# Gated delta rule on one core: 64x64 images for the triangular blocks, key weights put into the masked decays, and another order of the work

## What was changed

L and A of a pair are put into one tile, `both`. GpSimd multiplies the masked decays by the key weights (`weigh_decay`), and VectorE multiplies a whole bank of products (512 columns) by them in one instruction, where it had three. With the weights in A, u is no longer scaled: ScalarE copies it, and also copies the first chunk's output rows; the weights enter `k_rest` through a small `rest_weight`. LT is sent to DRAM as full 64x64 images (two DMAs in place of eight), and the 16x16 blocks are read from the image (four DMAs in place of one); the inverses go back by four DMAs in place of one into an image whose other blocks are zero, and come in by two in place of eight. VectorE does the substitution ahead of the convolution taps, and TensorE makes the last products before the state update. `weigh_key` is moved ahead of `decay_k`.

```diff
+        rest_weight = sb("rest_weight", [P, 2, NT])
         k_rest = sb("k_rest", [P, 2, B, P])
         v_tok = sb("v_tok", [P, 2, NT, P])
         g_tri = sb("g_tri", [P, NG, B, P])
         decay = sb("decay", [P, NG, B, P])
         decay_incl = sb("decay_incl", [P, NG, B, P])
-        LT = sb("LT", [P, 2, NG, B, P])
-        AT = sb("AT", [P, 2, NG, B, P])
+        both = sb("both", [P, 2, NG, B, 2, P])
+        AT, LT = both[:, :, :, :, 0], both[:, :, :, :, 1]
...
                 def send_blocks(n, par):
                     if n > 0:
-                        sp.wait_ge(small_L_loaded, n * 16)
-                    sp.wait_ge(LT_done, (n + 1) * NG * B)
-                    for blk in range(NBLK):
-                        rows = slice(blk * BLK, (blk + 1) * BLK)
-                        sp.dma_start(blocks_L[blk].rearrange("x j i -> j x i"),
-                                     LT[rows, par, :, :, rows].rearrange("p q b t -> p (q b) t"))\
-                            .then_inc(blocks_out, 16)
-                    sp.wait_ge(blocks_out, (n + 1) * NBLK * 16)
+                        sp.wait_ge(small_L_loaded, n * PER * 16)
+                    sp.wait_ge(both_done, (n + 1) * 2 * NG)
+                    for h, half in enumerate(HALVES):
+                        sp.dma_start(image_L[h].rearrange("x j i -> j x i"),
+                                     LT[half, par, :, :, half].rearrange("p q b t -> p (q b) t"))\
+                            .then_inc(image_L_out, 16)
+                    sp.wait_ge(image_L_out, (n + 1) * 2 * 16)
                     if n > 0:
                         sp.wait_ge(small_done, n * SMALL_STEPS)
-                    sp.dma_start(small_L[:, :, :], blocks_L.rearrange("k x j i -> (k x) j i"))\
-                        .then_inc(small_L_loaded, 16)
+                    for blk in range(PER):
+                        rows, part = slice(blk * BLK, (blk + 1) * BLK), slice(32 * blk, 32 * (blk + 1))
+                        sp.dma_start(small_L[part, :, :], image_L[:, :, rows, rows].rearrange("h x j i -> (h x) j i"))\
+                            .then_inc(small_L_loaded, 16)
                 def fetch_blocks(n):
                     sp.wait_ge(small_done, (n + 1) * SMALL_STEPS)
                     if n > 0:
-                        sp.wait_ge(TB_loaded, n * NBLK * 16)
+                        sp.wait_ge(TB_loaded, n * 2 * 16)
+                    for blk in range(PER):
+                        rows, part = slice(blk * BLK, (blk + 1) * BLK), slice(32 * blk, 32 * (blk + 1))
+                        sp.dma_start(image_T[:, :, rows, rows].rearrange("h x j i -> (h x) j i"), small_T[part, :, :])\
+                            .then_inc(small_T_out, 16)
+                    sp.wait_ge(small_T_out, (n + 1) * PER * 16)
+                    if n > 0:
                         sp.wait_ge(TT_done, ((n - 1) * NL + 1) * NG)
-                    sp.dma_start(blocks_T.rearrange("k x j i -> (k x) j i"), small_T[:, :, :])\
-                        .then_inc(small_T_out, 16)
-                    sp.wait_ge(small_T_out, (n + 1) * 16)
-                    for blk in range(NBLK):
-                        rows = slice(blk * BLK, (blk + 1) * BLK)
-                        c0 = blk * BLK % D
-                        sp.dma_start(TB[rows, :, :, c0:c0 + BLK].rearrange("p q b t -> p (q b) t"),
-                                     blocks_T[blk].rearrange("x j i -> j x i")).then_inc(TB_loaded, 16)
+                    for h, half in enumerate(HALVES):
+                        sp.dma_start(TB[half, :, :, :].rearrange("p q b t -> p (q b) t"),
+                                     image_T[h].rearrange("x j i -> j x i")).then_inc(TB_loaded, 16)
+                sp.dma_start(image_T.rearrange("h x j i -> (h x j i)").rearrange("(p n) -> p n", p=P),
+                             I_["zeros"][:, 0:2 * NG * B * D * D // P]).then_inc(image_zero, 16)
...
                     next_products(2)
+                    next_products(3)
                     update_state(p, par)
                     for hd in range(2):
                         out_rows(p, par, hd)
-                    next_products(3)
                     read_state(p, par)
...
+                def copy_u(p, q):
+                    act.wait_ge(u_in_psum, p * NG + q + 1)
+                    nc.scalar.copy(u[:, q], G[q][:, :, 0:D]).then_inc(u_done, 1)
...
                     for hd in range(2):
+                        copy_u(p, hd)
+                    for hd in range(2):
                         rows = slice(hd * D, (hd + 1) * D)
                         act.wait_ge(state_in_psum, p * 2 + hd + 1)
                         nc.scalar.copy(state[rows, :, :], G[2 + hd][rows, :, 0:D]).then_inc(state_done, 1)
+                    for hd in range(2):
+                        act.wait_ge(o_in_psum, p * NG + hd + 1)
+                        nc.scalar.copy(o_tok[:, 0:NT:2, hd * D:(hd + 1) * D], G[hd][:, :, 0:D])\
+                            .then_inc(o_first_done, 1)
...
+                    for hd in range(2):
+                        copy_u(p, 2 + hd)
...
-                    left = rest[:, bass.ds(2 * p, 2), 4 * m:4 * m + 4:2].rearrange("p h b -> p b h")
+                    dve.wait_ge(rest_weight_done, p + 1)
+                    left = rest_weight[:, :, 4 * m:4 * m + 4:2].rearrange("p h b -> p b h")
...
+                    dve.wait_ge(k_weight_done, p + 1)
+                    nc.vector.tensor_tensor(rest_weight[:, :, :], k_weight[:, par, :, :],
+                                            rest[:, bass.ds(2 * p, 2), :], ALU.mult).then_inc(rest_weight_done, 1)
...
-                def weigh_kk(p, par, m, hd):
-                    ch, pairb = m // 2, m % 2
-                    q = 2 * ch + hd
+                def weigh(p, par, m):
+                    pairb = m % 2
                     dve.wait_ge(kk_in_psum, p * NG + m + 1)
-                    dve.wait_ge(decay_done, p * NG + q + 1)
-                    prod = PS[:, 2 * pairb + hd, :].rearrange("p (e a t) -> p e a t", e=2, a=2)
-                    for e in range(2):
-                        b = 2 * pairb + e
-                        weight = k_weight[:, par, hd, 2 * b + ch:2 * b + ch + 1]
-                        nc.vector.scalar_tensor_tensor(out=LT[:, par, q, b, :], in0=prod[:, e, 1, :], scalar=weight,
-                                                       in1=decay[:, q, b, :], op0=ALU.mult,
-                                                       op1=ALU.mult).then_inc(LT_done, 1)
-                def weigh_qk(p, par, m, hd):
-                    pairb = m % 2
-                    q = 2 * (m // 2) + hd
-                    dve.wait_ge(masked_done, p * NG + q + 1)
-                    prod = PS[:, 2 * pairb + hd, :].rearrange("p (e a t) -> p e a t", e=2, a=2)
-                    nc.vector.tensor_tensor(AT[:, par, q, 2 * pairb:2 * pairb + 2, :], prod[:, :, 0, :],
-                                            decay_incl[:, q, 2 * pairb:2 * pairb + 2, :], ALU.mult)\
-                        .then_inc(AT_done, 1)
-                def weigh(p, par, m):
                     for hd in range(2):
-                        weigh_kk(p, par, m, hd)
-                    for hd in range(2):
-                        weigh_qk(p, par, m, hd)
+                        q = 2 * (m // 2) + hd
+                        dve.wait_ge(weighed_done, p * NG + q + 1)
+                        prod = PS[:, 2 * pairb + hd, :].rearrange("p (e a t) -> p e a t", e=2, a=2)
+                        nc.vector.tensor_tensor(both[:, par, q, 2 * pairb:2 * pairb + 2], prod,
+                                                bc(decay_incl[:, q, 2 * pairb:2 * pairb + 2, :], 2, 2), ALU.mult)\
+                            .then_inc(both_done, 1)
...
                     if after_n:
                         for m in range(2):
                             lengths(n + 1, 2 + m)
-                            decay_k(n + 1, 1 - par, m)
                     if behind:
                         gate_out(n - 1, 1 - par)
+                    if after_n:
+                        weigh_key(n + 1, 1 - par)
+                        for m in range(2):
+                            decay_k(n + 1, 1 - par, m)
                     for q in range(NG):
                         mask_join(n, 1, q)
                         if after_n and q >= 2:
                             stretch_v(n + 1, 1 - par, q - 2)
                     for q in range(NG):
                         take_delta(n, 1, q)
-                    if after_n:
-                        weigh_key(n + 1, 1 - par)
...
-                def scale_u(p, par, hd, ch):
-                    dve.wait_ge(u_in_psum, p * NG + 2 * ch + hd + 1)
-                    nc.vector.tensor_tensor(u[:, 2 * ch + hd], G[2 * ch + hd][:, :, 0:D],
-                                            bc(k_weight[:, par, hd, ch:NT:2], 2, D),
-                                            ALU.mult).then_inc(u_done, 1)
...
                     next_weigh(0)
```

(88 more changed lines are left out.)

## The computation

```python
# hidden 4 x 256 x 256, 32 heads, key and value width 64
q, k, v = split(causal_conv4(x @ w_qkv.T))       # four taps for each channel
g    = -exp(A_log) * softplus(a + dt_bias)       # log decay, per head and token
beta = sigmoid(b)
q = l2norm(q) * 64 ** -0.5
k = l2norm(k)
for t in range(256):                             # lax.scan, for each batch and head
    S = S * exp(g[t])
    delta = (v[t] - k[t] @ S) * beta[t]
    S = S + outer(k[t], delta)
    o[t] = q[t] @ S
o = o * rsqrt(mean(o * o) + eps) * norm_weight * sigmoid(z)
out = o.reshape(4, 256, 2048) @ w_out.T
```

## Baseline

| | before |
|---|---|
| time, median of three | 1669.64 us |
| the profiled execution: its time, its span | 1662.67 us, 1660.7 us |
| busy, share of the span: TensorE / VectorE / ScalarE / GpSimd | 79% / 60% / 29% / 24% |
| granted TensorE clock, mean | 0.911 of full |
| weighing L, 256 x 128x128 (L1808) on VectorE | 344 ns each |
| convolution tap, 96 x 128x1024 (L1762) on VectorE | 1282 ns each |
| masked decay, 64 x 128x512 (L2032) on GpSimd | 1263 ns each |
| round, from the first TB matmul of one to that of the next | 707.52 to 776.31 us |

### One profiled run, no edit

The page is one execution under the profiler, slowest core; times in us unless marked ns, Lnnn a source line. Parts: engine busy times, 40 slices in busy tenths (PEclk is TensorE's granted clock), DMA queues, the critical chain, the costliest instruction groups (busy, mean ns, idle before and its releaser), DMA issues. The chain is left out here.

```text
span 1660.7 us, 31792 instructions
## 1 busy us (share of the span) xinstructions
PE 1315.0 (79%) x12724; PEld 953.2 (57%) x12724; DVE 998.8 (60%) x2529; ACT 476.0 (29%) x1041; POOL 400.3 (24%) x350
## 2 busy tenths in 40 slices
PE   2888858856879897888978889788897987885685
PEld 1555544533657566576665666656666665674452
DVE  2888851245775767757677576775767767643222
ACT  0444431222332322323223232332323323112120
POOL 1000003034124122241322413224132241211304
PEclk9999978977899899998999899998998999985798
DMA  5000023610100100001010010100101001002272
GB/s 171 1 1 1 1 80 120 192 54 29 27 14 18 30 8 24 13 19 30 8 24 12 19 30 8 24 11 20 30 8 24 9 23 17 8 11 59 93 220 89
DMA packets 105260, 65.56 MB, mean 39 GB/s; under 512 B 75493, under 2 KB 92924, under 8 KB 105056
## 3 DMA queue, kind: packets, MB, share of 16 engines
q1 hardware_dynamic: 102048, 55.49, 12.7%
q0 software_dynamic: 3072, 8.11, 1.6%
HBM read 50.22 MB, written 17.83 MB: 41 GB/s over the span
## 5 line engine op out<-in xcount | busy, mean ns | idle before, releaser
L1352 PE MATMUL psum<-d_xT,d_w_pair 128*128 128x512 f32 x384 | 183.8, 618 | 4.8 <-DMA d_w_pair<-in_d_w_pair 4.7
L1762 DVE SCALAR_TENSOR_TENSOR d_conv_qk<-d_pad,d_w_pair,d_conv_qk 128x1024 f32<-128x1024 f32 x96 | 121.7, 1282 | 71.3 <-ACT d_conv_qk L1660 70.1
L1426 PE MATMUL psum<-d_ident,d_TB 64*64 64x64 f32 x1024 | 57.3, 307 | 123.5 <-DMA d_TB<-small_blocks 123.5
L2037 POOL TENSOR_TENSOR d_o_sum_e<-d_o_sum,d_q_floor 128x16 f32<-128x16 f32 x16 | 17.1, 1066 | 488.4 <-DVE d_o_sum L1831 488.4
L1426 PEld LDWEIGHTS psum<-d_ident,d_TB 64*64 64x64 f32 x1024 | 54.6, 218 | 126.5 <-DMA d_TB<-small_blocks 126.5
L1808 DVE SCALAR_TENSOR_TENSOR d_LT<-psum,d_k_weight,d_decay 128x128 f32<-128x128 f32 x256 | 72.0, 344 | 80.1 <-PE psum L1411 79.5
L2032 POOL TENSOR_TENSOR d_decay_incl<-d_decay,tri_incl 128x512 f32<-128x512 f32 x64 | 79.0, 1263 | 166.6 <-ACT d_decay L1667 166.6
L1352 PEld LDWEIGHTS psum<-d_xT,d_w_pair 128*128 128x128 f32 x384 | 69.6, 193 | 76.2 <-issue 67.0
L1636 ACT COPY d_pad<-psum 128x512 f32<-128x512 f32 x96 | 56.4, 587 | 194.5 <-PE psum L1352 194.5
L1854 DVE TENSOR_TENSOR d_joined<-psum,d_off_mask 128x256 f32<-128x256 f32 x128 | 54.2, 424 | 95.7 <-PE psum L1435 94.1
L1671 ACT COPY d_TN<-psum 128x256 f32<-128x256 f32 x128 | 47.7, 372 | 178.9 <-PE psum L1426 174.2
(11 more groups left out here) (211 smaller groups left out, 2827.2 us busy)
## 6 DMA issues: line engine op xcount, KB each, us to landing
m_w_gu<-in_m_w_gu SPq DMA_DIRECT2D x32, 352.0 KB, 5.2
d_w_pair<-in_d_w_pair SPq DMA_DIRECT2D x16, 518.0 KB, 3.6
m_w_d<-in_m_w_d SPq DMA_DIRECT2D x32, 176.0 KB
m_rows<-slot_rows SPq DMA_DIRECT2D x32, 128.0 KB, 3.0
slot_results<-m_res SPq DMA_DIRECT2D x32, 128.0 KB, 5.5
d_w_out<-in_d_w_out SPq DMA_DIRECT2D x16, 128.0 KB, 2.2
small_blocks<-d_LT SPq DMA_DIRECT2D x128, 16.0 KB, 1.7
d_small_L<-small_blocks SPq DMA_DIRECT2D x16, 128.0 KB, 2.0
```

The costliest lines, as they stand in the source:

```text
L1352: last = pe.matmul(PS[:, m % 4, :], w_pair[:, par, w0:w0 + P], xT[:, c, half * 512:(half + 1) * 512], start=(c == 0), stop=(c == KC - 1))
L1426: last = pe.matmul(C[q][half, b, :], inv[half, q, b, :], ident2[half, :], start=True, stop=True)
L1762: nc.vector.scalar_tensor_tensor(out=conv_of(par, j), in0=pad[:, j, :, tap:tap + T], scalar=w_pair[:, par, w0:w0 + 1], in1=conv_of(par, j) ...
```

## Forecast, written ahead of the run

The prediction took one delta-rule round, about 68.8 us with 15 in sequence, as the bound, ending in TensorE's wait for TB. About 2.7 us saved per round, 40 us in all, took 1669.6 to 1629 us, range 1592 to 1657.

## On the chip

Change in run time: -3.7%.

The changed kernel takes 1606.61 us (median of four runs, 1599.53 to 1611.44), against 1669.57 us for the kernel before in the same comparison: a ratio of 0.9626, with a 95% interval of 0.9577 to 0.9675. That is faster by 63 us. The profiled execution after took 1611.44 us, with a span of 1609.7 us, 51.0 us less than the span before.

A forecast was written before the change was run, and what follows sets the result against it.

The forecast's parts named there:

- The limit of the round is the wait for TB: At the end of a delta-rule round, TensorE stands idle for 7.79 us until TB has come from DRAM.
- The earlier substitution is the gain: On VectorE, substitution ahead of the taps: begun at about 756, ending near 765, some 4.5 us earlier.
- The merge ends about 3 us earlier: After TB lands, VectorE masks the first join at once, near 779 against 780.90; the merge ends about 3 us earlier.
- The images make no DMA cheaper: DRAM transfers: two large and four middling issues each way get no cheaper than eight (3.78 us); way back allowed 9 us.
- Eight GpSimd instructions ahead of the products: GpSimd: eight instructions, formerly four, delay the first weighing from 738.33 to about 740.5 and the second chunk's chain over 1 us.
- VectorE, with the taps behind the substitution: Taps of 1.3 us each follow the substitution, so VectorE is free only near 779, where it was at 777.
- The new place of the key weight: In the second merging level, the key weight's new place costs 0.6 us.
- Fifteen rounds, and nothing outside: Whole kernel: about 2.7 us won in each of 15 rounds, 40 us in all.
- The strongest way to the other side: Late image reads and large writes stall VectorE at the substitution and TensorE: 2 us more a round, 1700 us; slower 0.11.
- The rival reading: Gain comes from work taken off VectorE; the order alone would give under half, 1640 us or more; no chance given.

## Afterwards

### Why the prediction was right, and where its sum was off

The main cause of the 63 us is one step: VectorE now makes the substitution of the 16x16 blocks ahead of the convolution taps, not behind two of them and in pieces. With that order alone in the kernel before, the time was 1593.2 us for 1671.6; with everything of the change but that order it was 1687.8 us. In the changed kernel the substitution ends 30.3 to 31.5 us after the start of the decays in place of 37.1, and TensorE's idle time until the inverses are back from DRAM falls from 7.92 to 3.89 us in the mean of 14 rounds. A smaller part is the stretch from the first turn to the first delta, 8.06 in place of 8.55 us. Of the rest of the change, the new weighing (weights in the masked decays, whole banks of products on VectorE, copies on ScalarE, the last products earlier) brings 5.5 us more on top of the new order (1593.2 to 1587.7), and the images cost about 19 us.

Point by point, the forecast being 1629 us by 2.7 us in each of 15 rounds (40 us won, 63 measured):

- **The limit of the round is the wait for TB.** Right. It had 7.9 us, and 4.03 of the 4.74 us that a round became shorter came out of it.
- **The earlier substitution is the gain, put at 4.5 us.** Right in kind, too small: it ends 5.6 to 6.8 us sooner. It starts at 21.9 to 23.2 us after the decays, where 23.6 had been assumed, and lasts 8.3 us in the mean with what stands inside it, where the forecast's times leave 9; the scaling of u (0.75 us) is gone from it. L was sent at 13.6 us in place of 16.0, but that is not what it needed: with the order alone L was sent at 16.0, and the substitution still started at 23.3 us in the mean.
- **The merge ends about 3 us earlier; less 0.6 us, this is put at 2.7 us a round.** This is the term that was mis-sized. The first delta comes 4.7 us sooner, 47.9 us after the decays in place of 52.6. The working does not come out either: 3 less 0.6 is 2.4 us, and 15 such rounds are 36 us, not 40.
- **The images make no DMA cheaper; 9 us for the way back.** Right: 9.2 us in the mean of 14 rounds, and 8.8 with the old order, for 7.0 before. With the old 16x16 blocks put back into the changed kernel it is 7.2 us, and the time is 1587.7 us: the images cost about 19 us. With the old order, where nothing hides them, they cost 33.8 us (1687.8 against 1653.9).
- **Eight GpSimd instructions ahead of the products hold the first weighing until 8.1 us after the decays and push the chain back by over 1 us.** This step failed. Only three of the eight stand ahead of the first weighing. They were done at 5.3 us, and it started at 5.86 us, as before (5.92). The second weighing, behind five of them, waits 1.00 us for GpSimd, and the last solve of the first chunk starts 0.5 us late, 8.76 for 8.22. By the end of reading the state the delay is gone, 16.30 us for 16.46. Before, TensorE waited 0.62 us there for VectorE's scaling of u; now ScalarE copies u, and TensorE makes the fourth products in that gap. Which of the two closed it was not tried apart.
- **VectorE, with the taps behind the substitution, is free only 46.6 us after the decays.** Off by 1.5 us: it is free at 45.1, for 44.5 before. The substitution ended sooner than assumed, and the taps behind it too. This is the next limit. With the old blocks put back TensorE waits for it in 13 of 14 rounds; in the changed kernel the four rounds in which the first delta starts first, at 45.7 to 46.3 us, all take 63.3 us, as nine of 14 do with the old blocks.
- **The new place of the key weight costs 0.6 us in the second merging level.** It costs nothing in all: first delta to next decays is 16.93 us for 16.99. Inside, TensorE's waits for `d_v_tok` grew from 1.05 to 1.34 us in the mean, and the wait ahead of the next decays fell from 0.53 to 0.15.
- **Fifteen rounds, and nothing outside.** The sum left out what came ahead of the second round. Ahead of the first decays 2.9 us were lost. The image is filled with zeros by a DMA issued ahead of the first weights, and TensorE waited 7.12 us for these in place of 4.69 (4.57 with the old blocks put back). In the first round 5.8 us were lost. With the old blocks it took 54.10 us, so 3.6 of them are the images, and 2.2 are the new weighing, over the 51.88 us of the order alone: L is sent 14.15 us after the decays there, for 13.11. By luck this went against the under-sized rounds and brought the forecast closer: 14 rounds at 4.74 us give 66.4 us.
- **The strongest way to the other side, a late L behind which VectorE and TensorE stand.** VectorE does stand for it, 3.8 us in the mean, about as long as it stood before at that place, ahead of its first tap (3.95), and TensorE does not: the subtraction for the second chunk comes after only three rows of the substitution, and the last solve of the second chunk starts 25.8 us after the decays, for 26.0 before. The stretch to the end of projecting z is 19.66 us in both kernels.

The rival reading, that the 63 us come from the work taken off VectorE (its busy time fell by 63.5 us, by chance the same number), does not hold. With the new weighing alone, 1.1% were won (1653.9 us, ratio 0.9886); with the order alone VectorE keeps all its work, and 4.5% were won. The parts inside the new weighing were not tried apart.

The Trainium skill, in DMA: Bandwidth & Descriptors, section Specifications, says that transfers below 512 bytes don't reach line rate. These traces agree for pieces of 256 bytes: 256 KB in such pieces landed in 4.2 to 4.7 us, and the 512 KB of zeros, in rows of 4 KB, in 4.6 us. Both layouts stay under 512 bytes, with 64 bytes before. The profile counts 75,493 packets under 512 B before and 139,509 after. The way back became about 2 us longer and the way out about 1.3 us (8.8 us in the mean from the first send of L to the start of the substitution, 7.5 with the old blocks put back). How much of this is due to the size of the pieces and how much to their number was not separated.

### What to carry to other kernels

Look for the longest wait of the limiting engine, follow it back through the DMAs to the work that feeds them, and put that work first on its engine, even if the engine then stands still ahead of it. Here VectorE stood 4.6 us in each round ahead of the substitution, where it had stood 3.9 us ahead of a tap, and the round became 5.0 us shorter. Fewer DMA issues are no gain by themselves: count the pieces and the bytes too, and place the layout's cost on the chain before adopting it. When two engines' orders change together, price both, and count which instructions really stand ahead of the one that waits.

### What the runs showed of the hardware

- **Larger DMAs of short rows.** An issue of 256 pieces of 64 bytes (16 KB) landed in 1.7 to 1.8 us; one of 1,024 pieces of 256 bytes (256 KB) took 4.2 to 4.7 us. The issues themselves took longer too: two large ones 1.31 us in all, or 0.65 us each, where eight small ones took 3.76 to 3.78 us, or 0.47 us each. So sending L took 4.9 us from the first issue to the next step (679.33 to 684.20), no less than the 5.0 us before (748.38 to 753.41), and what the fewer issues saved went into the landing. Reading the blocks out of the image in four strided DMAs instead of one of whole rows then came on top: from the first issue to the start of the substitution 3.7 us in the mean, and 2.1 with the old blocks put back.
- **The granted clock of TensorE after a pause.** In the changed kernel the stretch from the first turn to the first delta took 9.10 us at a granted clock of 0.70 in one round, after 4.5 us of idle time, and 6.65 us at 1.00 in another, after 3.2 us. In the list: the stretch, then busy us of each engine, the clock, the DMA share and GB/s.

```profile
639.90:649.00 9.10, 9.06 (x144) 7.95 (x144) 6.84 (x10) 3.28 (x7) 6.58 (x3) 0.70 0.08 29
1223.60:1230.30 6.70, 6.67 (x146) 5.73 (x146) 6.59 (x8) 2.68 (x6) 6.54 (x3) 1.00 0.09 36
```

  A mean of 0.70 lies between the two levels, 1.2 and 2.4 GHz. The length of the pause alone does not decide it: after 3.65 us of idle time the stretch still took 6.66 us, and after 3.12 us it took 8.16 us in another round, at a granted clock of 0.79. In the four rounds in which it took 6.65 or 6.66 us the whole round took 63.3 us. Rounds differ by up to 3.3 us (63.3 to 66.6) for this and for the time that TB lands, and this kernel's runs spread over 12 us. What decides between the rounds stays open.
- **A GpSimd product beside VectorE's taps.** The product that makes `d_o_out` took 1.90 us before, when VectorE stood still, and 2.75 us after, in 14 rounds each; it began at 709.91, and the tap that was running ended at 710.90, about 1 us later. The masked decays on GpSimd, some of them beside VectorE's weighing of products from PSUM, took 1,263 ns before and 1,265 ns after.

```profile
709.91 2.75 POOL L2049 TENSOR_TENSOR d_o_out<-d_o_tok,d_o_rnorm 128x1024 f32<-128x1024 f32 x1
```

  The Trainium skill, in SBUF — State Buffer, section SBUF: two separate sides, says that an operation of VectorE with two inputs in SBUF and one of GpSimd that reads SBUF lock each other out for a whole instruction. The product takes 0.85 us longer than alone here, and 0.99 us of the tap were left when it began, which fits.
